# Decoder of two layers on one core: moving a ternary product, a quantisation and the order of eight attention items

## The diff under test

1. The ternary product of half 1, before ahead of the causal loop, goes into steps 0 and 1; its addition to x and the norm behind it into steps 1 and 2; the projections of half 1 one step later.
2. The four roundings of half 0, before two each in steps 14 and 15, go one each into steps 13, 14, 15 and 16.
3. The first eight items are taken in the order (group 0, sequences 0 and 1), (1; 0, 1), (0; 2, 3), (1; 2, 3). Half 1's quantised copies are then first read in slot 4. The addition of half 1's causal output and its two norms go into slots 0 and 1 of VectorE and GpSimd, the rounding, two kinds each, into slots 2 and 3. All six projection tiles of group 1 are prepared in slots 0 and 1, three in each; those of group 2 in slots 6 and 7.
4. The probabilities' layout and the rounding's buffers get memory of their own.

```diff
-C_SPLIT = {2: "x", 3: "q", 4: "k", 5: "v"}
-OUT_STEP, QUANT_STEP = 10, 13
+C_SPLIT = {3: "x", 4: "q", 5: "k", 6: "v"}
+OUT_STEP, QUANT_STEP = 10, 12
+QUANTISED = {13: 0, 14: 1, 15: 2, 16: 3}
...
+ITEM_ORDER = [(0, 0), (0, 1), (1, 0), (1, 1), (0, 2), (0, 3), (1, 2), (1, 3)]
+ITEM_ORDER += [(g, s) for g in range(2, G) for s in range(B)]
+FIRST_SLOT = {g: ITEM_ORDER.index((g, 0)) for g in range(G)}
+HEAD_SLOTS = {1: (0, 0, 0, 1, 1, 1), 2: (6, 6, 6, 7, 7, 7), 3: (9, 9, 11, 11, 8, 8)}
+HEAD_SLOTS.update({g: tuple(B * (g - 1) + 1 + w // 2 for w in range(6)) for g in range(4, G)})
+OUT_SLOTS = {0: 2, 1: 3, 2: 10}
+OUT_SLOTS.update({g: B * g for g in range(3, G)})
...
@@ TensorE: a slot
                     if o.projects:
                         project_item(o, 0)
-                    if o.n == 0:
-                        heads_out(1)
                     if o.weights:
                         next_weights(o)
                     if o.outputs:
                         output_item(o)
                     if o.projects:
                         project_item(o, 1)
+                    if o.n == 0:
+                        heads_out(1)
                     if o.scores:
                         turn_item_heads(o)
-                    if o.n == 1:
+                    if o.n == 2:
                         turn_tokens("Q", 1, twice[1], normed_count("Q2"))
@@ TensorE: the causal steps
-                ternary(1)
                 for i in range(STEPS + 1):
...
+                    if i == 0:
+                        ternary_in(1)
+                    if i == 1:
+                        ternary_out(1)
@@ ScalarE: a slot
-                    if o.n == 1:
+                    if o.n == 2:
                         take_affine(1)
-                        for m in range(len(KINDS)):
-                            scale_kind(1, m)
+                        scale_kind(1, 0)
+                        scale_kind(1, 1)
+                    if o.n == 3:
+                        scale_kind(1, 2)
+                        scale_kind(1, 3)
@@ VectorE: a slot
+                    if o.n == 1:
+                        normalise("Q1", 1, x[1], xn[1], None)
+                        take_moments("Q2", 1, xn[1])
                     if o.projects:
                         normalise_item(o)
+                    if o.n == 0:
+                        add("Yc", 1)
+                        take_moments("Q1", 1, x[1])
                     if o.n == 1:
-                        for m in range(len(KINDS)):
-                            quantise(1, m)
+                        normalise("Q2", 1, xn[1], twice[1], normed[1])
+                    if o.n in (2, 3):
+                        quantise(1, 2 * o.n - 4)
+                        quantise(1, 2 * o.n - 3)
@@ VectorE: the causal steps
-                ternary_tail(1)
-                layernorm_x("C", 1)
                 for i in range(STEPS + 1):
+                    if i == OUT_STEP + 2:
+                        normalise("Q2", 0, xn[0], twice[0], normed[0])
...
+                    if i == 1:
+                        ternary_tail(1)
+                        take_moments("C", 1, x[1])
+                    if i == 2:
+                        normalise("C", 1, x[1], xn[1], normed[1])
...
-                    if i == QUANT_STEP + 1:
-                        quantise(0, 0)
-                        quantise(0, 1)
-                    if i == QUANT_STEP + 2:
-                        quantise(0, 2)
-                        quantise(0, 3)
+                    if i in QUANTISED:
+                        quantise(0, QUANTISED[i])
                 take_heads(STEPS - 1)
-                add("Yc", 1)
-                layernorm("Q1", 1, x[1], xn[1], None)
-                layernorm("Q2", 1, xn[1], twice[1], normed[1])
@@ GpSimd
                 for n in range(len(KINDS)):
                     split(0, n)
+                visit(SLOTS[0])
                 root_of("Q1", 1)
                 root_of("Q2", 1)
-                for o in SLOTS[0:2]:
+                visit(SLOTS[1])
+                for o in SLOTS[2:4]:
                     visit(o)
-                for n in range(len(KINDS)):
-                    split(1, n)
-                for o in SLOTS[2:ITEMS]:
+                    split(1, 2 * o.n - 4)
+                    split(1, 2 * o.n - 3)
+                for o in SLOTS[4:ITEMS]:
                     visit(o)
@@ memory
-        c.probs_laid = c.second[:].rearrange("p (k j n) -> p k j n", k=2, j=BLOCKS)
+        c.laid = sb("laid", P, 2048)
+        c.probs_laid = c.laid[:].rearrange("p (k j n) -> p k j n", k=2, j=BLOCKS)
```

More of the change, by code:

```diff
@@ L165 @@
 LN_STAGES = ("R", "H", "T", "C", "Q1", "Q2", "M")
-C_SPLIT = {2: "x", 3: "q", 4: "k", 5: "v"}
-OUT_STEP, QUANT_STEP = 10, 13
+C_SPLIT = {3: "x", 4: "q", 5: "k", 6: "v"}
+OUT_STEP, QUANT_STEP = 10, 12
+QUANTISED = {13: 0, 14: 1, 15: 2, 16: 3}
 SQUARE = ("q", "k", "v", "out")
-WEIGHTS, ADD, HEADS_T, OUT, SCORES = 0, 2, 3, 6, 8
-FILL_BANKS = (5, 6, 4, 7, 4, 5, 6, 7, 4, 5, 6, 7)
+ADD, HEADS_T, OUT, SCORES = 0, 1, 4, 6
+FILL_BANKS = (4, 7, 4, 5, 6, 7, 4, 5, 6, 7)
+W_BANKS = (5, 6, 7)
 W_FILLS = 6
@@ L178 @@
 KIND_ORDER = (0, 2, 3, 1)
+ITEM_ORDER = [(0, 0), (0, 1), (1, 0), (1, 1), (0, 2), (0, 3), (1, 2), (1, 3)]
[5 more added lines that the diff above has]
+OUT_SLOTS.update({g: B * g for g in range(3, G)})
+W_PLAN = {}
+for g in range(1, G):
+    for w in range(6):
+        W_PLAN.setdefault(HEAD_SLOTS[g][w], []).append((g, w))
+for g in range(G):
+    W_PLAN.setdefault(OUT_SLOTS[g], []).extend([(g, 6), (g, 7)])
+HI_ORDER = [(0, w) for w in range(4)] + [at for n in sorted(W_PLAN) for at in W_PLAN[n] if at[1] not in (4, 5)]
 class Slot:
     def __init__(self, n):
-        self.n, self.g, self.s = n, n // B, n % B
+        self.n = n
         self.projects = n < ITEMS
-        self.weights = n < ITEMS and (self.s == 0 or n < ITEMS - B)
+        self.weights = W_PLAN.get(n, ())
         self.scores = 1 <= n <= ITEMS
@@ L192, in __init__ @@
         self.outputs = 4 <= n
-        self.group_of_average, self.seq_of_average = divmod(n - 3, B)
-        self.group_of_output, self.seq_of_output = divmod(n - 4, B)
+        if self.projects:
+            self.g, self.s = ITEM_ORDER[n]
+        if self.averages:
+            self.group_of_average = ITEM_ORDER[n - 3][0]
+        if self.outputs:
+            self.group_of_output, self.seq_of_output = ITEM_ORDER[n - 4]
         self.par = n % 2
 SLOTS = [Slot(n) for n in range(ITEMS + 4)]
[L201 to L205, removed]
 def plan_slot(f, o):
@@ L217, in plan_slot @@
         f.plan(1, ("proj", o.n, 1))
-    if o.n == 0:
[L219 to L222, removed]
+    for i, (g, w) in enumerate(o.weights):
+        f.plan(W_BANKS[i], ("W", g, w))
     if o.outputs:
@@ L227, in plan_slot @@
         f.plan(3, ("proj", o.n, 3))
+    if o.n == 0:
+        f.plan(4, ("Yc", 1, 0))
+        f.plan(5, ("Yc", 1, 1))
     if o.scores:
         fill(*range(HEADS_T, HEADS_T + 3))
-    if o.n == 1:
-        f.plan(5, ("xT", "Q", 1, 0))
-        f.plan(6, ("xT", "Q", 1, 1))
+    if o.n == 2:
+        f.plan(4, ("xT", "Q", 1, 0))
+        f.plan(7, ("xT", "Q", 1, 1))
     if o.averages:
@@ L337, in plan_front @@
     take(*[("S", 0, n) for n in range(HG)])
-    for n, name in enumerate((("xT", "T", 1, 0), ("xT", "T", 1, 1), ("Yt", 1, 0), ("Yt", 1, 1))):
-        f.plan(4 + n, name)
     turns = 0
@@ L355, in plan_front @@
         for h in range(2):
+            if h == 1 and i == 0:
+                turn(("xT", "T", 1, 0), ("xT", "T", 1, 1))
+            if h == 1 and i == 1:
+                turn(("Yt", 1, 0), ("Yt", 1, 1))
             if h == 1 and i in C_SPLIT:
@@ L363, in plan_front @@
             if h == 0 and i in FIRST_STEPS:
-                turn(*[("first", w) for w in FIRST_STEPS[i]])
+                turn(*[("W", 0, w) for w in FIRST_STEPS[i]])
         if i < STEPS:
@@ L426, in front_stage @@
         pT = [c.work[:, s:s + 3, :] for s in (30, 33)]
-        y16 = [c.work[:, b:b + 2, :].bitcast(BF16) for b in base]
-        e16 = [c.work[:, b + 2:b + 4, :].bitcast(BF16) for b in base]
+        y16 = [w[:, 0:2, :].bitcast(BF16) for w in (c.work[:, 0:4, :], c.quant)]
+        e16 = [w[:, 2:4, :].bitcast(BF16) for w in (c.work[:, 0:4, :], c.quant)]
         twice = [c.work[:, b + 4:b + 6, :].rearrange("p a (b n) -> p (a b) n", b=2) for b in base]
@@ L534, in _ @@
                 for w in range(W_FILLS):
-                    fills.wait_full(sp, ("first", w))
+                    fills.wait_full(sp, ("W", 0, w))
                 load_heads(1)
                 for o in SLOTS:
[L538 to L543, removed]
+                    for g, w in o.weights:
+                        fills.wait_full(sp, ("W", g, w))
+                    for g in range(1, G - 1):
+                        if o.n == max(HEAD_SLOTS[g]):
+                            load_heads(g + 1)
+                    for g in range(G - 1):
+                        if o.n == OUT_SLOTS[g]:
```

(80 more changed lines are left out.)

## The program it belongs to

```python
x = x + recurrence(ln(x)); x = x + experts_by_token(ln(x))
x = x + einsum('bsi,oi->bso', ln(x), ternary_quantize(W)) + bias      # ternary product
x = x + causal_attention(ln(x))                                       # 16 heads of 16
h = layernorm(ln(x)) * ln_w + ln_b                                    # second norm, "Q2" in the kernel
for kind in ("q", "qx", "k", "v"):                                    # four quantised copies of h
    xq[kind] = fp8(bf16(clip(h / in_scale[kind], -448, 448)))
# grouped attention: 8 groups of 2 query heads, head size 128, self side and context side
q, qx = ln(xq["q"] @ wq), ln(xq["qx"] @ wqx);  k, v = ln(xq["k"] @ wk), xq["v"] @ wv
kx, vx = ln(ctx @ wkx), ctx @ wvx
cat = [softmax(q k^T) v, softmax(qx kx^T) vx]
x = x + fp8(cat / smooth) @ wproj.T * scale
x = x + mixture(ln(x))
```

## The kernel as it stood

| what | value |
|---|---|
| median of three runs | 1041.68 us |
| profiled execution, its time | 1039.22 us |
| profiled execution, its span | 1037.4 us |
| busy PE, DVE, ACT, POOL | 916.7, 722.1, 565.1, 149.4 us |
| busy share of the same | 88%, 70%, 54%, 14% |
| mean granted clock of TensorE | 0.951 |
| chain that ended last | PE 48%, DVE 15%, ACT 7% |

### One profiled run, no edit

One profiled execution on the slowest core, in us unless ns is written; L12 is line 12 of the kernel. 1 busy time (PEld: TensorE's weight loads), 2 busy tenths in 40 slices (PEclk: granted clock), 3 DMA queues, 4 the chain that ended last, 5 costly groups with the idle time before them and its releaser, 6 DMA issues.

```text
span 1037.4 us, 15820 instructions
## 1 busy us (share of the span) xinstructions
PE 916.7 (88%) x5254; PEld 688.3 (66%) x5254; DVE 722.1 (70%) x1549; ACT 565.1 (54%) x2101; POOL 149.4 (14%) x194
## 2 busy tenths in 40 slices
PE   6989896999866599999999999999999989689896
PEld 3647664666545478778778787787787777555443
DVE  4664545567774678888878878787878776685553
ACT  4452233545443577777767767677776766431311
POOL 2001202000032321212121212121111111000000
PEclk9999998899888699999999999999999999789997
DMA  6010000000100033242332331422422432210000
GB/s 209 1 45 17 0 1 1 2 1 1 42 1 21 1 94 90 57 122 55 75 108 69 95 91 48 115 66 72 113 66 58 149 96 65 59 40 1 11 10 21
DMA packets 64083, 56.80 MB, mean 55 GB/s; under 512 B 11201, under 2 KB 62978, under 8 KB 64002
## 3 DMA queue, kind: packets, MB, share of 16 engines
q1 hardware_dynamic: 63904, 55.76, 20.0%
q10 hardware_dynamic: 98, 0.03, 0.0%
HBM read 21.15 MB, written 1.05 MB: 21 GB/s over the span
## 4 chain that ended last, share of the span: by engine, by line
PE 48%; DVE 15%; ACT 7%; issue 2%; POOL 0%; DVEq 0%; ACTq 0%
PE ps L856 10%; PE ps L815 7%; PE ps L884 7%; PE ps L869 7%; PE ps L934 5%; PE ps L843 4%; ACT group_probs L1233 4%; PE ps L830 3%; DVE group_cat L116 3%; DVE group_cat_y L115 2%; DVE score_bias L1622 2%; PE ps L778 1%; DVE front_work L1574 1%; DVE group_cat_e L114 1%; DVE group_cat_e L113 1%
## 5 line engine op out<-in xcount | busy, mean ns | idle before, releaser
L1233 ACT ACTIVATE group_probs<-ps,score_bias 128x256 f32<-128x256 f32 x256 | 117.4, 484 | 58.0 <-DVE score_bias L1622 58.0
L815 PE MATMUL ps<-group_w_hi,xq 128*128 128x256 f32 (+1 forms) x512 | 132.1, 298 | 17.0 <-POOL xq L1941 9.8
L1190 ACT ACTIVATE group_squares<-ps 128x128 f32<-128x128 f32 x384 | 103.8, 297 | 72.8 <-PE ps L815 62.6
L1622 DVE TENSOR_REDUCE score_bias<-ps 128x2 f32<-128x512 f32 x128 | 88.2, 691 | 71.7 <-PE ps L869 71.7
L815 PE MATMUL ps<-group_w_lo,xq 128*128 128x256 f32 (+1 forms) x512 | 124.8, 285 | 0.0
L869 PE MATMUL ps<-group_kT,group_qT 128*128 128x256 f32 x512 | 119.2, 387 | 2.3 <-ACT group_qT L1199 2.3
L869 PEld LDWEIGHTS ps<-group_kT,group_qT 128*128 128x128 f32 x512 | 99.5, 195 | 29.4 <-issue 16.9
L856 PE MATMUL ps<-group_probsT,group_values 128*128 128x512 f32 x256 | 116.1, 596 | 0.0
L815 PEld LDWEIGHTS ps<-group_w_hi,xq 128*128 128x128 f32 x512 | 101.0, 197 | 19.6 <-DVE group_heads L1608 7.6
L815 PEld LDWEIGHTS ps<-group_w_lo,xq 128*128 128x128 f32 x512 | 101.4, 198 | 0.8
L884 PE MATMUL ps<-group_wp_hi,group_cat 128*128 128x256 f32 x256 | 69.3, 306 | 33.7 <-DVE group_cat L116 33.7
(11 more groups left out here) (253 smaller groups left out, 1783.2 us busy)
## 6 DMA issues: line engine op xcount, KB each, us to landing
group_probsT<-second SPq DMA_DIRECT2D x512, 64.0 KB, 2.1
group_raw_p<-in_L_xattn_wproj_dram SPq DMA_DIRECT2D x16, 256.0 KB, 3.4
group_raw_w<-in_L_xattn_wq_dram SPq DMA_DIRECT2D x8, 256.0 KB, 3.0
group_raw_w<-in_L_xattn_wqx_dram SPq DMA_DIRECT2D x8, 256.0 KB, 3.1
group_raw_w<-in_L_xattn_w_kv_x_dram SPq DMA_DIRECT2D x16, 128.0 KB, 3.3
x_all<-in_x_dram SPq DMA_DIRECT2D x2, 512.0 KB, 6.1
front_work<-in_ctx_dram SPq DMA_DIRECT2D x1, 1024.0 KB, 6.4
group_raw_w<-in_L_xattn_wk_dram SPq DMA_DIRECT2D x8, 128.0 KB, 3.1
```

Of the source, the lines that this page charges most:

```text
L815: last = pe.matmul(c.ps[:, bank, at:at + width], x_, w[:, k, col:col + width], start=k == 0 and m == 0, stop=k == KD - 1 and m == 1)
L1190: act.activation(c.squares[:, t, 3 * i + h, :], c.ps[:, bank, h * HD:(h + 1) * HD], ACT.Square, accum_out=c.head_sum[:, t, 3 * i + h:3 * i ...
L1233: last = act.activation(c.probs[:, side, h, t, :], c.ps[:, fills.bank(name), t * S:(t + 1) * S], ACT.Exp, bias=c.score_bias[:, i:i + 1], a ...
L1622: v.tensor_reduce(c.score_bias[:, i:i + 2], c.ps[:, bank, :].rearrange("p (t n) -> p t n", n=S), AX.X, ALU.max, negate=True).then_inc(nega ...
```

## Forecast, written ahead of the run

The prediction took PE to bound the kernel from 392 us on and to starve before; 1041.7 - 24 (slots 0 to 3) - 2 (ternary product) - 2 (last causal steps) = about 1014 us, 8 in 10 between 1005 and 1028.

## Measured

Faster: a run takes 1.5% less time than it did.

The changed kernel takes 1023.46 us (1023.17 to 1027.22, four runs) against 1040.66 us for the kernel before (1037.32 to 1043.27, four runs): ratio 0.9845, 95% interval 0.9807 to 0.9882, some 17.2 us less. The profiled executions span 1037.4 us before and 1021.4 us after, 16.0 us less.

The account below looks back on a forecast made before the run.

Parts of the forecast that it names:

- The steady items: From 392 us on: four slots take 70.2 us with PE busy for 67.1, bound by PE and left as they are.
- The first four slots, 24 us: Slots 0 to 3, 304 to 392 us: estimated at 11, 14, 20 and 19 us, 64 in place of 88.
- what stays: In slots 0 to 3: filling of the pipeline and, in slots 2 and 3, DVE's roundings ahead of the row maxima.
- a deadline at slot 4: In the first slots: half 1's chain is due at slot 4 instead of slot 2; no size of its own.
- The slow clock: Slots 0 to 3, PE's mean clock 0.79: part of its loss was counted within the 24 us.
- The ternary product, 2 us: Ahead of the causal steps PE idles 4 us of 10; steps 0 and 1 fill about 2, the rest returns as DVE's work.
- One rounding per step in half 0, 2 us: Last causal steps, DVE busy for 13.2 of 14.0 us: a rounding per step eases this by about 2 us.
- The fourth rounding: In the last causal step: in the case for a slower kernel, this late rounding costs 4 us.
- The way to the other side: Slots 0 to 3 wait on DVE, 22 us each, and a late rounding costs 4: about 1044 us; chance of slower 0.02.

## Looking back

### Why the prediction was right in direction and range, and where its sum failed

The prediction was 1014 us (1005 to 1028), 27 us less than before; measured were 1023.46 us, 17.2 us less. The main cause of the gain is the one named: TensorE starved in the first four items while the second half of the tokens was normed and rounded, and the change puts useful products there. Its waits for that half's quantised copies fell from 9.8 to 3.5 us, and its wait of 7.2 us for heads behind that half's norms is gone. The item part of the change alone, everything else as before, took 10.2 us off the kernel. That cause carries 10.4 of the 16.0 us between the profiled spans; the ternary product's move carries 4.0, and the other 1.7 us by which slot 0 begins earlier lie in the last causal steps. The medians of the two parts alone, 10.2 and 2.1 us, don't add up to 17.2 us; the traces do account for the whole.

**What bounds the kernel elsewhere: right in the main.** The steady items were said to be bound by TensorE and untouched. One item comes every 17.55 us in both traces, with TensorE busy for 67.3 of 70.2 us over four of them in the changed kernel. It isn't the only bound: in most items it waits about 1 us for VectorE's rounding ahead of the output product (14 waits, 14.4 us, from 450 to 800 us).

**The first four slots, 24 us: the step that failed.** The prediction took 88 us for them before and 64 us after. Both ends were off. The 88 us were counted from 304 to 392 us, which takes in the end of the causal steps and the beginning of slot 4; between the first products of slot 0 and of slot 4 there are 82.7 us. After, the four slots take 12.5, 14.1, 18.1 and 21.5 us, 66.2 in all, against estimates of 11, 14, 20 and 19. That makes 16.5 us. And 6.1 of them were given back, which the prediction had no term for: it took the slots behind as untouched. But the late roundings hold slot 3's maxima, softmax and output rounding, so slot 4's output product comes 4.1 us later after the slot's start than before (8.9 and 4.8 us), and slot 5's comes 2.0 us later behind that one. 10.4 us are left where 24 were put.

**Why it isn't more: VectorE's amount of work in slots 2 and 3.** The prediction named these roundings, ahead of the row maxima, as what stays, and put nothing for what they do to the slots behind. With three of the four operations of each rounding of half 1 left out, the kernel took 1016.70 us, 6.8 us less, and the stretch to slot 5 shrank by 7.7 us for 7.8 us less of VectorE's work. With the maxima put ahead of the roundings it took 1025.04 us, no measurable difference: TensorE's wait for score banks fell from 6.5 to 1.8 us and its wait for quantised copies rose from 3.5 to 8.8. Its one profile has the stretch to slot 5 3.4 us shorter, at a higher clock, so order may still be worth a little; the larger part is the work.

**Both halves of the mechanism were needed.** The prediction spoke of moving the chain behind useful products and of a deadline at slot 4 in one breath. With the items in the old order and only the queue places new, the kernel took 1030.78 us, 7.3 us more than the change: all four roundings then lie in slot 1 and TensorE waits 10.6 us for them again. In the traces 4.4 of the 10.4 us come from the queue places and 6.0 from the item order.

**The slow clock: its worth isn't shown.** The prediction put part of the slow clock's loss into the gain. TensorE's busy time from slot 0 to slot 5 falls from 81.1 to 76.8 us, as the mean clock rises from 0.84 to 0.90. Of these 4.3 us, 1.9 are two weight tiles that the change turns one slot later; 2.4 are the same products at a higher clock. Less busy time isn't less time by itself: with the ternary product's move alone the busy time there fell by 1.7 us (81.1 to 79.4) and the stretch stayed at 105.3 us.

**The ternary product, 2 us: right in kind, small in size.** The prediction expected about half of the 4 idle us to return as VectorE's work in the steps. With this move alone slot 0 began 4.0 us earlier in the trace, so nothing returned there; the medians (1038.61 against 1040.66 us) show 2.1 us, with an interval of the ratio from 0.9963 to 0.9999.

**One rounding per step in half 0, 2 us: right in kind by the traces, its size open.** The saving that was named is real: the mask of a rounding takes 0.44 us in every one of these four, where two of them took 2.23 before. But the change takes the second norm to the head of step 12 to make room, which the prediction had no term for, and there TensorE waits for the copy behind it, until 267.7 us. From the averaging product of step 9 to that of step 12 the changed kernel takes 27.0 us, the kernel before 23.9; from step 12 to slot 0 it is 21.6 against 26.2. Net 1.5 us, and so it is over eight traces: 49.7 us on average with two roundings per step, 48.1 with one. With half 0's roundings alone put back the kernel took 1027.39 us, 3.9 us more than the change, but its trace shows 48.5 us in these steps, at a higher clock, and its loss elsewhere. What the spread brings to the whole kernel stays open. The fourth rounding, feared to cost 4 us in the last step, cost TensorE one wait of 0.5 us in slot 0.

**The way to the other side, partly right.** It was said that weight tiles and roundings in the first slots could hold them for 22 us each. Slot 3 came to 21.5 us, by the roundings; slots 0 and 1, which got the six tiles, took 12.5 and 14.1 us, near the 11 and 14 forecast, so the tiles cost little there.

Not tried: the roots of slot 1's heads still stand behind half 1's norms in GpSimd's queue, and VectorE waits 3.0 us for them at 322 us; whether that is worth anything was left open.

### What to carry to other kernels

Measure a stretch between the same two events in both kernels, and give the stretch behind it a term too: a pipeline that is late in one engine pays in the slots that follow. Check too that both stretches hold the same products. When a chain is moved off TensorE's path, add up the other engine's work in the slots that receive it (here 18.8 us of 22.0); if that comes near to the slot's length, a new order can bring little, and less work, or perhaps more slots, has to help. Engines take their queue in order, so a new place for one norm has to be judged by what stands right behind it. And for an effect of a microsecond or two, compare the granted clock of both stretches, and look at every trace that has either form of the code, before a single pair is believed.

### What the runs showed of the hardware

VectorE's mask waits for GpSimd. The same operation on 128x1024 values took 0.44 us alone and 2.23 to 2.25 us when GpSimd's subtraction (2.1 to 2.3 us) had started first; it ended 0.3 us after GpSimd did. In the timeline of the changed kernel:

```profile
346.60 2.25 POOL L1964 TENSOR_TENSOR xq<-front_quant 128x1024 fp32r<-128x1024 bf16 x1 [5.76 <-DVE front_quant L1596]
...
346.89 2.24 DVE L1594 TENSOR_SCALAR front_quant<-front_quant 128x1024 uint16<-128x1024 uint16 x1
```

The Trainium skill, page "SBUF — State Buffer", section "SBUF: two separate sides", says that the two engines share one port pair under an exclusive lock: a GpSimd instruction, or a VectorE one in a two-port performance mode or with two SBUF inputs, takes it whole, and the other waits. The trace agrees for this pair, with 0.44 and 2.24 us.

TensorE's clock fell in some executions in code that all kernels share. Windows of the changed kernel, and then of the one with less rounding, which differs from it only much later:

```profile
76.00:80.00 4.00, 4.00 (x35) 3.92 (x35) 0.16 (x1) 0.00 (x0) 0.26 (x2) 1.00 0.61 195
80.00:84.00 4.00, 4.00 (x20) 3.54 (x19) 0.88 (x2) 0.00 (x0) 0.94 (x1) 1.00 0.00 0
```

```profile
76.00:80.00 4.00, 4.00 (x32) 3.92 (x30) 0.32 (x1) 0.00 (x0) 0.00 (x0) 0.85 0.76 238
80.00:84.00 4.00, 4.00 (x13) 3.46 (x14) 0.16 (x1) 0.00 (x0) 1.20 (x2) 0.50 0.02 7
```

At 0.50, its 1.2 GHz level, TensorE ran 13 matmuls in those 4 us in place of 20 at 2.4 GHz, and the first causal steps began 4.1 us later (158.1 and 162.2 us). It was busy throughout these 8 us in both, and for 5.4 of the 8 us from 64 to 72 us in both, so its work doesn't tell the two apart; why one fell is open. The profiled kernel with half 0's roundings put back has the same loss.

The clock in slot 0 varies in the same way. With the item part of the change alone the slot took 11.0 us at a clock of 1.00; with the change less its spread of half 0's roundings it took 13.8 us at 0.79, for the same products. A few microseconds between two profiles, or between medians of four runs, can be this and no more. That is why the parts above were read between events of one trace, and why even these are uncertain by a microsecond or two.
